# Channel mix of a recurrent block: the first product as plain fp32 products in place of three products of rounded parts

### What does this kernel compute?

```python
xn = layernorm(x)
# RWKV block
h = layer_norm(xn, ln_att_g, ln_att_b); sx = time_shift(h)
k, v = mix(h, sx, mix_k) @ att_wk, mix(h, sx, mix_v) @ att_wv
r = sigmoid(mix(h, sx, mix_r) @ att_wr)
x2 = xn + (r * wkv(time_decay, time_first, k, v)) @ att_wo
h = layer_norm(x2, ln_ffn_g, ln_ffn_b); sx = time_shift(h)
kf = square(relu((h * ffn_mix_k + sx * (1.0 - ffn_mix_k)) @ ffn_wk))     # 128 -> 512
rf = sigmoid((h * ffn_mix_r + sx * (1.0 - ffn_mix_r)) @ ffn_wr)
s = x2 + rf * (kf @ ffn_wv)                                             # 512 -> 128
# experts: routed tokens through w1, w2; tokens over capacity through ow1, ow2
g = silu(moe(xn))
out = x + s * g
```

### What does the change do?

The product by `ffn_wk` becomes one plain fp32 matmul per chunk, read from the loaded weight and the mixed activation. The rounding of `ffn_wk` (`ffn_wk_a` on ScalarE, `ffn_wk_b` on GpSimd) and of the four activation blocks (`fk_a` on ScalarE, `fk_b` on VectorE) is gone, with their semaphores; VectorE's mixing of a later block now waits for the products that read the buffer. The order of the rest is as it was.

```diff
             wkv_times_r(0)
             wkv_times_r(1)
-            ffn_wk_b()
             wkv_products(2)
...
             def ffn_hidden(b, c):
 
                 n = b * HC + c
-                pe.wait_ge(s["fk_split_b"], b + 1)
+                pe.wait_ge(s["mixed_fk"], b + 1)
                 if n < 2:
                     pe.wait_ge((s["k_ready"], s["v_ready"])[n], BLOCKS)
                 else:
                     pe.wait_ge(s["ffn_relu_ready"], n - 1)
-                pe.wait_ge(s["w_split_b"], 2)
-                split_product(bank[3 + n % 2], b, c).then_inc(s["ffn_hidden_done"], 1)
+                nc.tensor.matmul(bank[3 + n % 2][:, :], weight("ffn_wk", c), mixed[:, b % 2, 0, :], start=True,
+                                 stop=True).then_inc(s["ffn_hidden_done"], 1)
...
-            def ffn_wk_a():
-                act.wait_ge(s["over_hidden_done"], BLOCKS * HC)
-                nc.scalar.copy(w_a[:, :], wts[:, wcol["ffn_wk"][0]:wcol["ffn_wk"][1]]).then_inc(s["w_split_a"], 1)
...
-            def fk_a(b):
-
-                act.wait_ge(s["mixed_fk"], b + 1)
-                if b < 2:
-                    act.wait_ge(s["over_hidden_done"], (3 + b) * HC)
-                else:
-                    act.wait_ge(s["ffn_hidden_done"], (b - 1) * HC)
-                nc.scalar.copy(act_a[:, b % 2, :], mixed[:, b % 2, 0, :]).then_inc(s["fk_split_a"], 1)
...
             expert_relu(0, 0)
-            ffn_wk_a()
             wkv_reciprocal(1)
...
                         dve.wait_ge(s["ffn_r_done"], b - 1)
-                        dve.wait_ge(s["fk_split_b"], b - 1)
+                        dve.wait_ge(s["ffn_hidden_done"], (b - 1) * HC)
...
-            def fk_b(b):
-
-                dve.wait_ge(s["fk_split_a"], b + 1)
-                if b < 2:
-                    dve.wait_ge(s["over_hidden_done"], (3 + b) * HC)
-                else:
-                    dve.wait_ge(s["ffn_hidden_done"], (b - 1) * HC)
-                nc.vector.tensor_tensor(act_b[:, b % 2, :], mixed[:, b % 2, 0, :], act_a[:, b % 2, :].bitcast(F32),
-                                        ALU.subtract).then_inc(s["fk_split_b"], 1)
...
             h3_normalise(2)
-            fk_b(0)
             x2_and_stats(3)
-            fk_b(1)
             ffn_mix(2)
             ffn_square(0, 0)
             ffn_square(0, 2)
             h3_normalise(3)
             ffn_square(1, 0)
-            fk_b(2)
             ffn_square(1, 2)
             ffn_mix(3)
             ffn_gated(0)
-            fk_b(3)
             ffn_square(2, 0)
```

More of the change, by code:

```diff
@@ L47 @@
 att_done x2_ready x2_stats x2_mv x2_var_eps x2_rstd h3_ready h3_turned h3T_ready h3_diff mixed_fk mixed_fr
-w_split_a w_split_b xn_split_a xn_split_b fk_split_a fk_split_b
+w_split_a w_split_b xn_split_a xn_split_b
 over_hidden_done over_hidden_ready over_out_done over_outT_ready over_turned over_ready
@@ L352, in ow1_b @@
                 weight_b("ow1", 0)
-            def ffn_wk_b():
-                weight_b("ffn_wk", 1)
             def gather(t):
@@ L1043, in _ @@
                 expert_relu(7, c)
-            fk_a(0)
             expert_bias(6)
@@ L1047, in _ @@
             expert_rows(6)
-            fk_a(1)
             copy_h3(2)
@@ L1061, in _ @@
             copy_h3(3)
-            fk_a(2)
             ffn_relu(1, 2)
@@ L1066, in _ @@
             ffn_square_act(1, 3)
-            fk_a(3)
             ffn_relu(2, 0)
```

### Where does the old version spend its time?

The page is one execution under the profiler, slowest core; times in us unless marked ns, Lnnn a source line. Parts: engine busy times, 40 slices in busy tenths (PEclk is TensorE's granted clock), DMA queues, the critical chain, the costliest instruction groups (busy, mean ns, idle before and its releaser), DMA issues.

```text
span 145.4 us, 1938 instructions
## 1 busy us (share of the span) xinstructions
PE 119.7 (82%) x536; PEld 83.8 (58%) x536; DVE 122.9 (85%) x243; ACT 92.4 (64%) x177; POOL 85.7 (59%) x87
## 2 busy tenths in 40 slices
PE   5997988999999589397598099899999999999021
PEld 5985835454675234253597099788876575567010
DVE  1999999999656999999999999999995980880993
ACT  3676959787996470972774546889689684543100
POOL 5698830487789887073587323406148878879600
PEclk9999999999999968959999857999999999999855
DMA  4989800001000005000025404630001111030042
GB/s 107 261 302 350 267 10 0 0 36 54 28 33 6 12 18 160 20 0 0 0 72 167 144 2 144 209 101 26 23 23 41 35 33 36 13 85 13 0 144 72
DMA packets 15097, 11.08 MB, mean 76 GB/s; under 512 B 1292, under 2 KB 13606, under 8 KB 14960
## 3 DMA queue, kind: packets, MB, share of 16 engines
q1 hardware_dynamic: 14064, 9.67, 22.0%
q0 software_dynamic: 1024, 1.30, 3.1%
HBM read 8.36 MB, written 3.41 MB: 81 GB/s over the span
## 4 chain that ended last, share of the span: by engine, by line
DVE 48%; issue 19%; POOL 17%; PE 8%; DMA 3%; SPq 1%; POOLq 0%; ACT 0%; DVEq 0%; ACTq 0%
POOL moe L362 9%; DVE mixed L1111 6%; POOL slot_rows L324 5%; DVE p_state L1228 4%; DVE gap L1214 4%; DVE xn L1102 3%; DVE h_tok L1102 3%; DVE q_state L1223 3%; DVE xn L1356 2%; PE bank L546 2%; DVE stats L1094 2%; DMA x_sb<-x_dram 2%; DVE bv L1248 2%; DVE bv L1232 2%; DVE num L1240 2%
## 5 line engine op out<-in xcount | busy, mean ns | idle before, releaser
L310 POOL TENSOR_TENSOR diff<-hT 128x512 f32<-128x512 f32 x8 | 9.4, 1170 | 21.2 <-ACT hT L908 14.0
L324 POOL DMA_INDIRECT slot_rows<-xn,slot x16 | 17.9, 1118 | 6.5 <-issue 4.4
L362 POOL DMA_INDIRECT moe<-y_rows,slot x16 | 17.5, 1096 | 6.1 <-issue 4.3
L506 PE MATMUL bank<-hid,wts 128*128 128x512 f32 x32 | 17.5, 700 | 2.1 <-ACT over_outT L863 2.1
L1111 DVE SCALAR_TENSOR_TENSOR mixed<-diff,par,hT 128x512 f32<-128x512 f32 x20 | 16.3, 872 | 0.0
L289 POOL TENSOR_TENSOR rstd<-var_eps,minus_half 128x4 f32<-128x4 f32 x12 | 14.0, 1182 | 3.3 <-DVE var_eps L1124 2.3
L473 PE MATMUL bank<-act_a,w_a 128*128 128x512 f32 x28 | 14.7, 526 | 0.1
L546 PE MATMUL bank<-e_hid,w_sb 128*128 128x160 f32 x64 | 11.4, 325 | 3.8 <-ACT over_outT L893 3.8
L506 PEld LDWEIGHTS bank<-hid,wts 128*128 128x128 f32 x32 | 7.2, 229 | 10.8 <-issue 7.7
L537 PE MATMUL bank<-xnT,w_sb 128*128 128x160 f32 x64 | 12.8, 331 | 0.0
L884 ACT ACTIVATE e_hid<-bank,par 128x160 f32<-128x160 f32 x32 | 11.1, 396 | 2.5 <-PE bank L537 1.5
(11 more groups left out here) (136 smaller groups left out, 298.4 us busy)
## 6 DMA issues: line engine op xcount, KB each, us to landing
w_sb<-w_dram SPq DMA_DIRECT2D x16, 256.0 KB, 3.1
wts<-weights_dram SPq DMA_DIRECT2D x1, 1152.0 KB, 8.5
x_sb<-x_dram SPq DMA_DIRECT2D x3, 256.0 KB, 3.3
out_dram<-x_sb SPq DMA_DIRECT2D x3, 256.0 KB, 2.2
slot_rows<-zeros SPq DMA_DIRECT2D x1, 640.0 KB, 9.9
mixed<-slot_rows SPq DMA_DIRECT2D x1, 640.0 KB, 4.5
y_rows<-y_sb SPq DMA_DIRECT2D x8, 80.0 KB, 1.6
x_sb<-x_dram SPq DMA_DIRECT2D x2, 128.0 KB, 2.3
```

The source lines that it names most:

```text
L324: nc.gpsimd.indirect_dma_start(slot_rows, bass.IndirectOffsetOnAxis(ap=slot[:, t:t + 1], axis=0), xn[:, t, :], None, bounds_check=SLOTS - ...
L362: nc.gpsimd.indirect_dma_start(moe[:, t, :], None, y_rows, bass.IndirectOffsetOnAxis(ap=slot[:, t:t + 1], axis=0), bounds_check=SLOTS - 1, ...
L506: last = nc.tensor.matmul(bank[6][:, :], weight("ow2", c), hid[:, b % 2, c, :], start=(c == 0), stop=(c == HC - 1))
```

### What were the times without the change?

| | before |
|---|---|
| measured, median of 3 runs | 148.11 us |
| profiled execution, span from first to last instruction | 145.4 us |
| PE, busy share of the span | 119.7 us, 82% |
| DVE | 122.9 us, 85% |
| ACT | 92.4 us, 64% |
| POOL | 85.7 us, 59% |
| mean granted clock of PE | 0.925 |
| chain that ended last | DVE 48%, issue 19%, POOL 17%, PE 8%, DMA 3% |

### What was predicted before the run?

Limits: VectorE's wkv chain to 95 us, TensorE from 95 to 105, GpSimd's gathers, gate products and VectorE's last additions from 108. Sum: 148.11 - 1.0 + 0.15 - 0.15 = 147.1 us, between 146.0 and 148.3.

### What happened to the run time?

The kernel now needs 0.66% more time.

The changed kernel takes 149.12 us (median of 20 runs, 147.62 to 150.21) against 148.01 us for the kernel before (20 runs, 147.19 to 150.35). The ratio is 1.0066, with a 95% interval from 1.0042 to 1.0090: slower by 1.0 us, where 1.0 us less was forecast, and above the upper bound of 148.3 us. The medians take in every execution, the ratios leave out the slow ones (over 1.5% above the kernel's fastest), so a ratio can differ a little from the quotient of the medians. The profiled execution of the changed kernel took 149.75 us, longer than the median; its span is 148.0 us against 145.4 us before, so the two traces differ by more than the kernels do: 2.6 us, against 1.1 us between the medians.

What follows compares the result with a forecast made beforehand.

Steps and rivals of the forecast that it cites:

- The weight's rounding is in VectorE's way, and 1.0 us goes with it.: VectorE's scalar_tensor_tensor on the wkv chain, beside GpSimd's subtraction: 1.75 us against 0.69 elsewhere, so about 1.0 us should go.
- The plain products are longer, and TensorE's slack hides all but the first.: TensorE's channel-mix products: one ahead of the last expert's turn adds 0.15 us; fifteen others, some 2.3 us, hide in 5.23 idle.
- the 0.15 us put down for the first: TensorE, ahead of the last expert's turn: one plain product, about 0.85 us against 0.70 split, adds 0.15 us to the path.
- The four activation splits leave ScalarE and VectorE at no cost, and may give a little back.: ScalarE and VectorE lose the activation splits at no cost; perhaps 0.1 to 0.3 us of hindered gathers comes back.
- The 0.1 to 0.3 us that was to come back: GpSimd's hindered gathers: perhaps this much regained once the activation splits leave ScalarE and VectorE; entered as 0.15 us.
- The strongest way to a slower kernel: GpSimd's difference for the last block, late, holds up the gathers.: Early 1.0 us only moved; later products delay the last block's transposed rows, GpSimd's gathers wait: about 148.6 us; slower, 0.12.

### Why was the prediction wrong?

The main cause of the slowdown is a buffer that is given back later. Before, TensorE read a rounded copy of the mixed activation, so VectorE could mix block 2 into the buffer of block 0 once block 0 had been split, which was done by 103.6 us; the mixing started at 106.3 us without a wait. In the changed kernel TensorE reads that buffer itself, and VectorE waits for all four products of block 0, until 110.3 us, idle for 3.78 us. With a buffer of its own for blocks 2 and 3 the changed kernel took 146.39 us, ratio 0.9897 (0.9857 to 0.9936), instead of 149.12 us; with nothing but that wait added, the kernel before took 149.68 us, ratio 1.0123 (1.0055 to 1.0190).

Point by point:

- *The weight's rounding is in VectorE's way, and 1.0 us goes with it.* Right. The VectorE operation that took 1.75 us beside GpSimd's subtraction takes 0.74 us without it, and without the rounding of the weight alone the kernel took 147.00 us, ratio 0.9933 (0.9902 to 0.9964). The Trainium skill's page "GPSIMD Engine Reference", section "Specifications", has GpSimd share its SBUF interfaces with VectorE, with contention when a VectorE instruction has two SBUF inputs. The trace agrees: this operation reads two tensors from SBUF.
- *The plain products are longer, and TensorE's slack hides all but the first.* Right. A plain product takes 0.86 us where three split ones took 0.70 us; with the long products alone the kernel took 147.68 us, ratio 0.9981 (0.9957 to 1.0006), so not even the 0.15 us put down for the first is seen. Most of the slack was used, though: in that run's trace TensorE's idle time ahead of the last block's turn is 1.21 us, 5.23 us before.
- *The four activation splits leave ScalarE and VectorE at no cost, and may give a little back.* This is the step that failed. The splits were work, and they were also the copy that freed the mixing buffer early; the changed wait stood in the diff and was given no price. In the trace of before the products of block 0 ended near 108.7 us, and the mixing started at 106.29 us: a wait of about 2.4 us could have been worked out from it; it was 3.78 us in the changed kernel and 2.59 us with the wait alone. The 0.1 to 0.3 us that was to come back is not shown: the two parts above make 0.9933 x 0.9981 = 0.9914 without it, which lies inside the interval of the changed kernel with a buffer of its own.
- *The strongest way to a slower kernel: GpSimd's difference for the last block, late, holds up the gathers.* The consequence was right and was given too little weight, 0.12; the source named for it was wrong. It is not the later products that delay the transposed rows but the mixing ahead of them: VectorE runs its queue in order, so the normalising of block 3, which could start at 107.8 us when it was put first, stood behind the waiting mixing. It slipped from 109.00 to 112.88 us, the transpose to 114.13 us, and GpSimd waited 1.73 us among the gathers. With that difference put two gathers later, the changed kernel took 147.38 us, ratio 0.9932 (0.9897 to 0.9966); with the normalising put ahead of the waiting mixing, 147.91 us, ratio 0.9959 (0.9921 to 0.9996). There is a second way to the end, by TensorE's late products: with the wait alone VectorE's last square fell beside GpSimd's gate products and took 4.74 us instead of 0.68 us, and TensorE waited 3.02 us for it. How the cost divides in that run is not shown; in the changed kernel most of it went by way of GpSimd, since moving the difference alone gave back 1.7 us. The Trainium skill's page "TensorE: Matmul & The Clock Gate", section "Architectural detail: the array is 16× 32×32, not 1× 128×128", calls the queues of ScalarE and VectorE strict FIFO; the trace agrees, with VectorE idle 3.78 us while the normalising stood behind.

The sum: without the weight's rounding, with the long products and with the added wait, each alone, the ratios multiply to 0.9933 x 0.9981 x 1.0123 = 1.0036, against 1.0066 measured. The remainder lies within the wait's own interval. It would also fit that the wait is longer in the full change, 3.78 us against 2.59 us in the trace with the wait alone, since four long products end later and the VectorE subtractions that filled the time are gone, or that TensorE's clock stays low for longer; no run takes these apart, and none leaves out the activation splits alone.

### What carries over to other kernels?

A copy made for one reason often does a second job: it lets its source be overwritten. When a change removes a copy, look for the wait that moves from the copy's end to the last reader's end, and give it a price from the timeline as one would an instruction. Then read what stands behind that wait in the same engine's queue: an engine that is not the bottleneck can still hold up one that is, and another buffer, or moving ready work ahead of the wait, may get back more than the removed work was worth.

### What did the runs show of the hardware?

TensorE's clock was not at the same level in each execution of the same program. The kernel before, in its trace, has one expert's eight products at 83 us in 2.50 us, after 3.81 us idle, and the transpose at 93 us in 0.63 us, after 0.62 us idle; its granted clock was 0.50 from 83.0 to 89.0 us, and 1.00 at 93 us:

```profile
83.31 2.50 PE L546 MATMUL bank<-e_hid,w_sb 128*128 128x160 f32 x8 [3.81 <-ACT over_outT L893]
...
93.11 0.63 PE L573 MATMUL bank<-ident,h_tok 128*128 128x128 f32 x4 [0.62 <-DVE h_tok L1102]
```

The kernel with the long products, whose program is the same up to there, has 1.35 us after 2.21 us idle, and 1.09 us after 2.94 us idle; its granted clock was 0.50 from 93.0 to 96.0 us. The changed kernel has the second pattern, with a granted clock of 0.50 from 92.0 to 97.5 us. Between 76 us and the first gather its trace goes from 1.1 us ahead of the trace of before to 0.9 us behind. One trace of each kernel would have put these 2 us on the change; how much of them is the change's, no run shows. The Trainium skill's page "TensorE: Matmul & The Clock Gate", section "What's actually happening", gives the two levels as 1.2 and 2.4 GHz; the pairs 2.50 and 1.35 us, and 1.09 and 0.63 us, are near that ratio.
